# A graph and delta-rule layer on one core: the work between the gates and the scan is put in another order

## The edit

TensorE's small routing products (`wsm`) are put ahead of the key projections, and the routing on the DVE ahead of the keys' norms. Squares move from the DVE to the ScalarE (ACT). The keys alone are transposed, by matmuls with the identity in halves of 64 columns, and the systems of all chunks are made, with three DVE operations a chunk; the weighted exponentials go to DRAM (`D_scratch`). The inverses then run on the DVE, with the queries' head sums and norms between their steps, and PE projects queries, values and gates beside them. Last a loop makes the attention factors of all chunks from the exponentials read back, with three DVE operations a chunk. The two products of a chunk are eight matmuls of 64x32 by 32 columns each on parts of the array, in place of four with copies that ACT staged. The loops over the chunks are unrolled. The norm weight is multiplied into `wo` by ACT, and no longer into the gates by GpSimd (POOL).

```diff
--- before.py
+++ after.py
...
+            for p in range(NC // 2):
+                q = p % 2
+                sp.wait_ge(S["lt_ok"], 2 * p + 2)
+                sp.dma_start(L_dram[p * 64:(p + 1) * 64, :].rearrange("(g h) (j i) -> (h j) g i", h=4, j=C),
+                             lt2[q].rearrange("p (g i) -> p g i", g=2 * SG)).then_inc(S[f"lt_st{q}"], 16)
+                sp.wait_ge(S["eb_ok"], 2 * p + 2)
+                sp.dma_start(D_dram[:, 2 * p:2 * p + 2, :].rearrange("p c n -> p (c n)"), ex2[q]).then_inc(S[f"ex_st{q}"], 16)
+                if p % 2 == 1 and p >= 3:
+                    four_in((p - 3) // 2)
+                for n in range(8 + 2 * p, min(10 + 2 * p, 4 * TT)):
+                    keys_out(n)
...
+            for t in range(TT):
+                sp.wait_ge(S["z_ok"], 2 * TT + 2 * t + 1)
+                for q in range(4):
+                    by_chunk(KV_dram[:, :, 128:256], t, q, heads(dbuf[:, (t % 2) * D:(t % 2 + 1) * D], q), S[f"v_st{t % 2}"])
+                sp.wait_ge(S["z_ok"], 2 * TT + 2 * t + 2)
+                for q in range(4):
+                    by_chunk(G_dram, t, q, gate[32 * q:32 * q + 32, :, t * 128:(t + 1) * 128], S["g_st"])
+                if t == TT // 2:
+                    inverses_out(0)
...
+            for p in range(2):
+                decays_in(p)
...
+            for p in range(NC // 2):
+                q = p % 2
+                sp.wait_ge(S["at_ok"], 2 * p + 2)
+                sp.dma_start(A_dram[:, 2 * p:2 * p + 2, :].rearrange("p c n -> p (c n)"), at2[q]).then_inc(S[f"at_st{q}"], 16)
+                if p + 2 < NC // 2:
+                    sp.wait_ge(S["at1_ok"], 2 * p + 2)
+                    decays_in(p + 2)
...
+            for c in range(NC):
+                if c >= 2:
+                    pool.wait_ge(S["d_mm"], c - 1)
+                nc.gpsimd.tensor_tensor(rg[c % 2], gw[:, c, 0:SG][:, :, None].to_broadcast([128, SG, C]),
+                                        f["le"][:, None, :].to_broadcast([128, SG, C]), ALU.mult).then_inc(S["rg_ok"], 1)
...
-            pool.wait_ge(S["gn_ok"], TT)
+            nc.gpsimd.memset(accf[:, 0:5120], 0.0).then_inc(S["zeros"], 1)
+            for c in range(NC):
+                if c >= 2:
+                    pool.wait_ge(S["w_mm"], c - 1)
+                nc.gpsimd.tensor_tensor(wd[c % 2], gw[:, c, 16:16 + X][:, :, None].to_broadcast([128, X, C]),
...
+                nc.scalar.activation(kq[:, 0, t, :], psum[:, RING[m_ % 4], :], ACT.Silu).then_inc(S["z_ok"], 1)
+                if m_ >= 2:
+                    act.wait_ge(S["sq_rd"], m_ - 1)
+                act.wait_ge(S["z_ok"], m_ + 1)
+                nc.scalar.activation((sqq if q else sqk)[t % 2], kq[:, 0, t, :], ACT.Square).then_inc(S["sq_ok"], 1)
...
+                if c >= 4:
+                    act.wait_ge(S["lt_ok"], c - 3)
+                    act.wait_ge(S[f"ex_st{c // 2 % 2}"], 16 * (c // 4))
+                nc.scalar.activation(of_chunk(ex2, c), psum[:, c % 2, 0:256].rearrange("p (g i) -> p g i", g=SG), ACT.Exp).then_inc(S["e_ok"], 1)
...
+            hidden_back(NT - 1)
+            routing_exp()
+            for t in range(6):
                 silu(0, t)
+            roots(0, 0, 0, TT // 2)
+            silu(0, 6)
+            silu(0, 7)
+            transposed(0, 0)
+            silu(0, 8)
+            transposed(0, 1)
+            transposed(0, 2)
+            silu(0, 9)
+            transposed(0, 3)
+            transposed(0, 4)
...
+            decay(0)
+            decay(1)
+            roots(1, 0, TT // 2, TT)
+            decay(2)
+            decay(3)
+            for t in range(TT // 2, TT):
+                transposed(0, t)
+            for c in range(4, NC):
+                decay(c)
+            act.wait_ge(S["wvg_in"], 48)
+            nc.scalar.activation(f["wo"], f["wo"], ACT.Copy, scale=f["onorm"]).then_inc(S["wo_ok"], 1)
...
+            for t in range(TT):
+                silu(1, t)
...
+            for t in range(TT):
+                value(t)
+                gate_value(t)
+                if t == 2:
+                    roots(2, 1, 0, TT)
+                if t >= 5:
+                    transposed(1, 2 * t - 10)
+                    transposed(1, 2 * t - 9)
...
-            def stage_kq(i, q):
-                for h2 in range(2):
-                    part = slice(64 * h2, 64 * h2 + 64)
-                    nc.scalar.activation(kbc[q][part, :, 32 * h2:32 * h2 + 32],
-                                         kqT[part, 0, bass.ds(i * 2 + q, 1)].rearrange("p c h i -> p (c h) i"),
-                                         ACT.Copy).then_inc(S["dkq_ok"], 1)
-                nc.scalar.activation(kqc[q].rearrange("p h (q i) -> p h q i", q=2), kqT[:, :, bass.ds(i * 2 + q, 1)].rearrange("p q c h i -> p (c h) q i"),
-                                     ACT.Copy).then_inc(S["dkq_ok"], 1)
...
+            def route(t):
+                for k in range(KC):
+                    m = nc.tensor.matmul(psum[:, 3, t * 20:(t + 1) * 20], hT[:, k, t * 128:(t + 1) * 128], wsm[:, k, :],
+                                         start=(k == 0), stop=(k == KC - 1), skip_group_check=True)
+                m.then_inc(S["sm_mm"], 1)
...
+            def inner(q, c):
+                n, b = (NC if q else 0) + c, (2, 4)[c % 2]
+                pe.wait_ge(S["kqT_ok"], q * TT + c // 4 + 1)
+                if n >= 2:
+                    pe.wait_ge(S["kk_rd"], n - 1)
+                for hp in range(4):
+                    hh, s_ = hp // 2, hp % 2
+                    for h2 in range(2):
+                        part, at_ = slice(64 * h2, 64 * h2 + 64), 64 * s_ + 32 * h2
+                        m = nc.tensor.matmul(psum[at_:at_ + 32, b, hh * 32:hh * 32 + 32], kqT[part, 1, c, hp, :], kqT[part, 1 - q, c, hp, :],
+                                             start=True, stop=True, skip_group_check=True, tile_position=(64 * h2, at_))
+                m.then_inc(S["kk_mm"], 1)
+            def system(c):
+                pe.wait_ge(S["rg_ok"], c + 1)
+                if c >= 2:
+                    pe.wait_ge(S["e_ok"], c - 1)
+                nc.tensor.matmul(psum[:, c % 2, 0:256], f["gt"], rg[c % 2].rearrange("p g i -> p (g i)"), start=True, stop=True,
+                                 skip_group_check=True).then_inc(S["d_mm"], 1)
+                inner(0, c)
+            def weights(c):
+                pe.wait_ge(S["wd_ok"], c + 1)
+                if c >= 2:
+                    pe.wait_ge(S["at_ok"], c - 1)
+                nc.tensor.matmul(psum[:, c % 2, 0:128], f["bd"], wd[c % 2].rearrange("p e i -> p (e i)"), start=True, stop=True,
+                                 skip_group_check=True).then_inc(S["w_mm"], 1)
...
-            for t in range(NT - 2):
-                project(0, t)
+            for t in range(NT - 1):
+                route(t)
             hidden_T(NT - 1)
+            project(0, 0, "wk")
             pe.wait_ge(S["ln_hT"], NT + NT)
-            for t in range(NT - 2, TT):
-                project(0, t)
-            pe.wait_ge(S["wq_in"], 16)
-            for t in range(TT):
-                project(1, t)
-                if t:
-                    transpose_tile(0, t - 1)
-            transpose_tile(0, TT - 1)
-            for t in range(TT):
-                transpose_tile(1, t)
+            route(NT - 1)
+            for t in range(1, 8):
+                project(t, t, "wk")
+            transpose_tile(0, 0)
+            project(8, 8, "wk")
+            transpose_tile(0, 1)
+            transpose_tile(0, 2)
+            project(9, 9, "wk")
+            transpose_tile(0, 3)
+            transpose_tile(0, 4)
...
+            for c in range(4):
+                system(c)
+            for t in range(TT // 2, TT):
+                transpose_tile(0, t)
+            for c in range(4, NC):
+                system(c)
+            pe.wait_ge(S["wq_in"], 16)
+            pe.wait_ge(S["e_ok"], NC)
+            pe.wait_ge(S["kk_rd"], NC)
+            for t in range(TT):
+                project(TT + t, t, "wq")
...
+            for t in range(TT):
+                project(2 * TT + 2 * t, t, "wv")
+                project(2 * TT + 2 * t + 1, t, "wg")
+                if t >= 5:
+                    transpose_tile(1, 2 * t - 10)
+                    transpose_tile(1, 2 * t - 9)
+            pe.wait_ge(S["z_ok"], 4 * TT)
+            for c in range(NC):
+                inner(1, c)
+                weights(c)
...
+                v.wait_ge(S["sq_ok"], q * TT + t + 1)
+                nc.vector.tensor_reduce(norms[:, q, t, :], (sqq if q else sqk)[t % 2].rearrange("p (h k) -> p h k", h=H), AX.X, ALU.add)\
+                    .then_inc(S["sq_rd"], 1)
...
+            def masked(q, c):
+                n, b = (NC if q else 0) + c, (2, 4)[c % 2]
+                v.wait_ge(S["kk_mm"], n + 1)
+                nc.vector.tensor_tensor((kka if q else kkl)[c % 2], psum[:, b, 0:64].rearrange("p (h i) -> p h i", h=2),
```

(200 more changed lines are left out.)

224 lines of the change are left out of this document (53 added, 171 removed).

## What the kernel has to compute

```python
scores = softmax(h @ Wgate)                       # routing: two of four experts for each node
w_full = top-2 of scores, divided by their sum
m = w_full > 0
q = l2norm(silu(h @ Wq)); k = l2norm(silu(h @ Wk)); v = silu(h @ Wv)
beta = sigmoid(h @ Wb) * m
g = where(m, -exp(A_log) * softplus(h @ Wa + dt_bias), 0)
def step(S, x):                                   # one node; S is 64x64 for each expert and head
    S = S * exp(g)
    delta = (v - k @ S) * beta
    S = S + outer(k, delta)
    return S, (q * DK**-0.5) @ S
core = sum over experts of w_full * outputs
core = core * rsqrt(mean(core * core) + 1e-5) * o_norm_weight * silu(h @ Wg)
x = x + core @ Wo
```

## The kernel as it stood

| what | value |
|---|---|
| median of 3 runs | 1361.76 us (1361.24 to 1364.95) |
| the profiled execution: its own time, its span | 1365.12 us, 1363.3 us |
| busy over the span: PE, DVE, ACT, POOL | 86%, 64%, 37%, 39% |
| last operation of the gates (DVE, L1187) ends | 763.1 us |
| gate tables stored (L296), read (L302), issues | 838.2 to 843.1 us, 845.1 to 848.7 us |
| PE's first matmul of the scan (L931) | 1095.1 us |
| PE, per tile of a projection (L839 with L844, L1022) | 4.32 us, 3.44 us |

### Its profile

The page is one execution under the profiler, slowest core; times in us unless marked ns, Lnnn a source line. Parts: engine busy times, 40 slices in busy tenths (PEclk is TensorE's granted clock), DMA queues, the critical chain, the costliest instruction groups (busy, mean ns, idle before and its releaser), DMA issues. The chain is left out here.

```text
span 1363.3 us, 25957 instructions
## 1 busy us (share of the span) xinstructions
PE 1172.5 (86%) x7702; PEld 542.1 (40%) x7702; DVE 866.5 (64%) x1580; ACT 500.1 (37%) x1131; POOL 528.3 (39%) x666
## 2 busy tenths in 40 slices
PE   6899999999999869999999997577991068999978
PEld 3323333333333324444444554344440035555544
DVE  4465666666656500554544566588999957888876
ACT  1144455555545401122221334556110035555531
POOL 1277777777777500000000000354121046676720
PEclk9899999999999979999999998877896579999989
DMA  5477888878888541200000314277215253443401
GB/s 187 145 255 256 258 273 259 256 255 275 260 257 268 166 185 45 79 0 0 1 0 0 124 35 72 62 177 177 78 39 162 46 179 72 84 78 72 83 15 68
DMA packets 212730, 180.70 MB, mean 133 GB/s; under 512 B 158031, under 2 KB 173647, under 8 KB 212530
## 3 DMA queue, kind: packets, MB, share of 16 engines
q1 hardware_dynamic: 185490, 92.99, 24.5%
q0 software_dynamic: 25920, 84.96, 20.2%
q10 hardware_dynamic: 1248, 1.91, 0.4%
HBM read 150.54 MB, written 29.27 MB: 132 GB/s over the span
## 5 line engine op out<-in xcount | busy, mean ns | idle before, releaser
L422 POOL DMA_INDIRECT arena<-P_scratch,arena x324 | 308.8, 953 | 112.1 <-issue 82.5
L748 PE MATMUL psum<-arena 128*128 128x512 f32 x648 | 307.7, 615 | 21.6 <-DVE arena L1109 15.5
L1109 DVE TENSOR_TENSOR arena<-psum,arena 128x512 f32<-128x512 f32 x324 | 215.3, 687 | 94.6 <-PE psum L748 46.8
L521 ACT ACTIVATE arena<-arena 128x512 f32<-128x512 f32 x324 | 201.6, 630 | 196.9 <-DVE arena L1109 194.0
L748 PEld LDWEIGHTS psum<-arena 128*128 128x128 f32 x648 | 114.0, 190 | 217.9 <-DVE arena L1109 115.5
L428 POOL MEMSET accT<- 128x512 f32 x1 | 0.5, 525 | 295.1 <-DVE xt L1179 295.1
L931 PE MATMUL psum<-accT,arena 64*32 64x256 f32 x1280 | 55.3, 396 | 68.4 <-DVEq L1341 67.3
L817 PE MATMUL psum<-arena 128*128 128x512 f32 x240 | 108.0, 593 | 0.6 <-ACT arena L540 0.6
L822 PE MATMUL psum<-arena,hT 128*128 128x512 f32 x240 | 107.9, 592 | 0.0
L455 POOL TENSOR_TENSOR arena<-accT,arena 128x512 f32<-128x512 f32 x79 | 82.3, 1042 | 41.1 <-issue 35.4
L761 PE MATMUL psum<-arena 128*32 128x512 f32 x648 | 87.6, 613 | 3.9 <-ACT arena L521 3.9
(11 more groups left out here) (208 smaller groups left out, 1683.2 us busy)
## 6 DMA issues: line engine op xcount, KB each, us to landing
arena<-ea_T SPq DMA_DIRECT2D x27, 768.0 KB, 5.9
arena<-P_scratch,arena POOLq DMA_INDIRECT x324, 3.8
L_scratch<-arena SPq DMA_DIRECT2D x40, 128.0 KB, 2.3
A_scratch<-arena SPq DMA_DIRECT2D x40, 128.0 KB, 1.7
arena<-KV_scratch SPq DMA_DIRECT2D x20, 256.0 KB, 2.7
accT<-X_scratch SPq DMA_DIRECT2D x80, 64.0 KB, 2.0
accT<-A_scratch SPq DMA_DIRECT2D x80, 64.0 KB, 2.1
arena<-wih_T SPq DMA_DIRECT2D x1, 3072.0 KB
```

The lines of the kernel that those rows point to most:

```text
L422: nc.gpsimd.indirect_dma_start(pg[:, k % PGN, :], None, P_dram, bass.IndirectOffsetOnAxis(ap=srci[:, k:k + 1], axis=0)).then_inc(landed[k ...
L521: nc.scalar.activation(rl[:, k % RLN, :], pg[:, k % PGN, :], ACT.Relu).then_inc(S["relu_ok"], 1)
L748: nc.tensor.matmul(psum[:, k % RB, :], ea[:, k // LAST % 2, (k % LAST) * TP:(k % LAST + 1) * TP], a["w1e"], start=True, stop=True).then_in ...
L1109: nc.vector.tensor_tensor(pg[:, slot, :], psum[:, k % RB, :], pg[:, slot, :], ALU.add)\
```

## Expected

Four stages in a row between gates and scan were taken to set the time: 51 + 9 + 64 + 2 + 131 + 63 = 320 us against 330, 10 less, and some 3 more at the scan, giving 1349 us, range 1325 to 1374.

## On the chip

The kernel now needs 3.4% more time.

The kernel got slower: 1408.21 us (median of 4 runs, 1407.49 to 1409.56) against 1361.5 us (median of 4, one run more than above), a ratio of 1.0338 with a 95% interval of 1.0319 to 1.0357. The span of the profiled execution grew from 1363.3 to 1405.7 us, by 42.4.

The account below looks back on a forecast made before the run.

Parts of the forecast that it names:

- 75 had been forecast: Systems' pass between gates and scan: 64 us for 40 chunks, 9 for the other transposes, 2 for the last stores.
- the four stages: Between gates and scan: keys, routing and queries; systems with attention factors; first inversion; second inversion; 330 us before, 320 forecast.
- Keys and routing, 51 us to the first system: Start of the stages: routing from near 769 us, hidden behind key projections on PE; first chunk at about 814, 51 us.
- A chunk's systems at 1.6 us, 64 us for the pass of 40: Systems' pass: DVE about 1.3 us a chunk, with PE's matmuls and DMA stores taken as 1.6, 64 us for 40.
- 9 us for the remaining transposes and 2 for the last stores: Around the systems' pass: the other key transposes hold PE some 9 us more, the last stores add 2 us.
- The inversions at 131 us with the queries' sums and norms between their steps: Both inversions: 77 + 59 us, less some 18, plus 13 for the queries' sums and norms: 131 us.
- The term taken off for gaps and for POOL's gate products: In the inversions: some 18 us less, for gaps and for POOL's gate products, which slowed the DVE.
- PE's projections of queries, values and gates fit beside the inversions: During the inversions: PE's queries, values, gates and transposes, about 121 us, fit beside the DVE's 131 us.
- The attention factors at 63 us: Last loop before the scan: 40 chunks at 1.5 us plus 3 us, 63 us.
- The scan a little shorter at its start: Start of the scan: its first chunks find their loads in place, some 3 us gained.
- The way to a slower kernel: Systems and attention-factor passes at 2.0 us a chunk, adding 36 us, giving 1385 us; chance of slower 0.26.

## Looking back

### Why the prediction was wrong

**The main cause: the pass that makes the systems of all 40 chunks took 123.3 us where 75 had been forecast, because two stores and the DVE's look-ahead formed a ring that let only one store of the weighted exponentials be in flight.** The store of the weighted exponentials of a pair of chunks stood in the queue behind the store of the pair's systems; the last of those systems stood on the DVE behind the weighted exponential of the next chunk; and that one needed the buffer that the preceding store frees. ACT waited 90.0 us of the pass for such stores. Undoing one link brought most of it back: with the two stores exchanged alone the pass took 93.1 us and the kernel 1380.76 us; with the DVE not one chunk ahead 88.8 and 1373.4; with a third buffer and both orders kept 92.7 and 1378.95. By the spans of the profiles, 28 to 34 of the 42.4 us of loss are this ring (by the median times, 27 to 35 of 46.7).

**The second cause: the trip through DRAM itself.** Before, systems and attention factors came from one exponential held on the chip. Making them in two passes stores 256 KB a pair and reads it back. With the exponentials neither stored nor read, which takes the ring away too, the kernel took 1353.48 us in one run, 20 to 27 us less than with one link of the ring undone. The pass then took 77.6 us, near the 75 of the forecast, and the attention factors 54.9 us where the others had 63.0 to 64.8. Neither cause alone explains the loss: with the ring opened and the trip kept, the kernel is still 0.7 to 1.3% slower than the one before.

The forecast had 320 us for the four stages, and 377 came. Of the 57 us, 48 are in the pass that makes the systems (30 to 34 by the ring, 11 to 16 by the stores of the trip, the rest of some 3 not explained) and 9 in the inversions.

Point by point:

- *Keys and routing, 51 us to the first system:* right. 763 to 813 us, and the routing began at 770.9 us where 769 was said.
- *A chunk's systems at 1.6 us, 64 us for the pass of 40:* the step that failed; a chunk took 3.1 us. The 1.6 was put together from rates, the DVE's 1.3 us, PE's matmuls, and the DMA share, and left waits at nothing. The DVE was faster than its rate (436, 430 and 219 ns, 1.1 us a chunk), and its sum is a floor only. The loop of waits had to be followed: which store frees the buffer, what must happen before that store goes out, and on which in-order queue each of these stands. By it a pair of chunks costs one landing, 4.1 us, plus the 1.7 us between; the measured period was 5.7 in the mean (19 stores from 828.2 to 931.6 us).
- *9 us for the remaining transposes and 2 for the last stores:* PE spent 6.3 us on the transposes, from 819.5 us; the inversion began 5.0 us after the DVE's last operation before it, waiting for the last stores. Neither matters beside the ring.
- *The inversions at 131 us with the queries' sums and norms between their steps:* 140.5 us. The inserted operations took 14.7 us, 13 were said. The term taken off for gaps and for POOL's gate products was too large, 18 us; the stage gave back 10. In the kernel before, ten DVE steps, each beside one of POOL's ten gate products, were longer than other steps of the same size, by 9.8 us in sum, which is about all of it. There was no gap between the two halves: the second began at 1031.6 us, 0.1 us after the first.
- *PE's projections of queries, values and gates fit beside the inversions:* right. PE was done with them at 1060.1 us, 17 us before the second half ended, in spite of waits for the queries' norms.
- *The attention factors at 63 us:* 62.5, but not for the reason given. The DVE waited 22.9 us of it for the exponentials to come back.
- *The scan a little shorter at its start:* 2.2 us, 3 were said.
- *The way to a slower kernel:* 1385 us, if both passes, systems and attention factors, ran at 2.0 us a chunk by PE's low clock or the packets of the stores. The sign was right, the mechanism wasn't, and the attention factors kept to 1.6 us a chunk. In the run with the two stores exchanged alone the granted clock in the systems' pass was 0.60 against 0.55 in the changed kernel, with the same instructions on PE and the same packets, and the pass was 30 us shorter.

The Trainium skill says on the page "DMA: Bandwidth & Descriptors", section "Anatomy of one DMA — SWDGE (gpsimd) path", that a semaphore wait happens on the issuing sequencer before dispatch and that the DMA engines themselves wait for none. That section is on DMAs issued by GpSimd; the stores here are issued by SyncE, and the trace of them agrees: exponentials that were ready at 840.53 us had their store issued at 847.30, and from 820 to 932 us the queue's stores of systems waited 51.9 us for the DVE before they were issued.

### What to carry to other kernels

Two buffers give overlap only if the store of one can go out while the other is being landed; check that by walking from "buffer free" once round through every in-order queue, and count the landings on the way. A look-ahead on one engine and a fixed order of stores on another, each sensible alone, close a ring together. When one loop is split into two passes, price what the first must keep for the second as a stage of its own. A sum of engine rates says nothing of such waits; it is the least that a loop can take.

### What the hardware showed that was not expected

The eight small matmuls of a chunk (16 passes of 64x32 by 32 columns) took 0.33 us at 1060 us, where the granted clock was 1.00 (the 2.4 GHz level), and 0.44 us after 1077 us, where it was 0.50 (1.2 GHz): a third longer, not twice.

```profile
1060.11 0.33 PE L887 MATMUL psum<-arena 64*32 64x32 f32 x16
...
1077.60 0.44 PE L887 MATMUL psum<-arena 64*32 64x32 f32 x16 [16.07 <-DVE arena L1316]
```

PE was no limit in either pass of the changed kernel: of the chain that ended last its matmuls have 0.6% from 826 to 932 us and 2.1% from 1080 to 1136 us.

The weighted product on the DVE (128x256) took 653 ns beside POOL's products in the loop before, and 436 ns in the same pass of the changed kernel, where POOL was busy 24 of 124 us and not 45 of 91. The inversion's steps show it too: 750 elements of the first half took 1414 ns in the mean of two before, one of them 1.89 us long, and 940 ns after, when POOL's products of the gates were gone. The long one, with the step ahead of it and the POOL product that ran beside it, in the kernel before:

```profile
1021.63 1.54 POOL L445 TENSOR_TENSOR hT<-hT,fixed 128x512 f32<-128x512 f32 x1 [4.82 <-ACT hT L638]
...
1021.11 0.94 DVE L1331 TENSOR_TENSOR arena<-accT 128x750 f32<-128x750 f32 x1
1022.08 1.89 DVE L1333 TENSOR_TENSOR accT<-accT,arena 128x750 f32<-128x750 f32 x1
```

Each of the ten products of the gates has one such step beside it, 0.95 to 1.09 us longer than its size takes elsewhere. No run takes POOL's products away alone, so the cause rests on this coincidence in time.
